# Layer norm scales in pairs, an input tile and the query weights in halves, and key weights before value weights

### Which function is being tuned?

```python
def attn(x):                               # x: (B, L, D) = (16, 2048, 1024)
    h = layernorm(x) * norm_w + norm_b
    q, k, v = split(h @ qkv_w.T + qkv_b)   # each (B, L, D)
    w = softmax(einsum('ncq,nck->nqk', q, k * L ** -0.5), axis=2)   # D x D
    a = einsum('nqk,nck->ncq', w, v)
    return a @ proj_w.T + proj_b + x

x = x + attn(layernorm(x))
x = x + ffn(layernorm(x))     # 1024 -> 4096 -> 1024, with a GELU in 2^-8 steps
```

### What was edited?

It acts on the first sequence alone. Tile 1 of the input is loaded in two column halves, as tile 0 already was. From tile 2 to tile 13, `std` and `finish_stats` work on two tiles at a time, after the statistics of the tile that follows the pair; the tiles 0, 1, 14 and 15 and the second sequence go one by one. The query weights come in four loads, of the left column half rows 0 to 3 and 4 to 7 and then of the right one, and `t1_tile` waits for each by itself. The key weights are loaded ahead of the value weights, and the bias sums of the value weights move from the query products to the softmax.

```diff
+TOKEN_GROUPS = [[0], [1]] + [[g, g + 1] for g in range(2, 14, 2)] + [[g] for g in range(14, 32)]
+GROUP_OF = {g: k + 1 for k, tiles in enumerate(TOKEN_GROUPS) for g in tiles}
...
-            for t in range(1, 16):
+            s.dma_start(out=xin[1][:, 0:512], in_=xs[128:256, 0:512]).then_inc(d_xin[1], 16)
+            s.dma_start(out=xin[1][:, 512:1024], in_=xs[128:256, 512:1024]).then_inc(S["d_half1"], 16)
+            for t in range(2, 16):
                 s.dma_start(out=xin[t][:], in_=x_tile(t)).then_inc(d_xin[t], 16)
...
-            s.wait_ge(d_wv[0], 32)
+            s.wait_ge(d_wk[0], 32)
             s.dma_start(out=nbb[:], in_=nbb_h).then_inc(S["d_nbb"], 16)
...
                 for j in range(8):
-                    if b == 0 and h == 0 and d == 7:
-                        t.wait_ge(d_wq[j // 4], 32)
+                    if b == 0 and i % 8 == 0 and j % 4 == 0:
+                        t.wait_ge(d_wq[2 * h + j // 4], 16)
...
             def finish_stats(g):
-                v.wait_ge(S["a_sd"], g + 1)
-                v.reciprocal(out=sr[:, g:g + 1], in_=sd[:, g:g + 1]).then_inc(S["v_sr"], 1)
-                v.wait_ge(S["v_sr"], g + 1)
-                v.tensor_scalar(out=nms[:, g:g + 1], in0=mv[:, g, 0:1], scalar1=sr[:, g:g + 1], scalar2=-1.0,
-                                op0=ALU.mult, op1=ALU.mult).then_inc(S["v_nms"], 1)
+                k, n = GROUP_OF[g], len(TOKEN_GROUPS[GROUP_OF[g] - 1])
+                v.wait_ge(S["a_sd"], k)
+                v.reciprocal(out=sr[:, g:g + n], in_=sd[:, g:g + n]).then_inc(S["v_sr"], 1)
+                v.wait_ge(S["v_sr"], k)
+                v.scalar_tensor_tensor(out=nms[:, g:g + n], in0=mv[:, g:g + n, 0], scalar=-1.0, in1=sr[:, g:g + n],
+                                       op0=ALU.mult, op1=ALU.mult).then_inc(S["v_nms"], 1)
...
             stats(1)
             finish_stats(1)
-            for g in range(2, 17):
-                if g < 16:
-                    stats(g)
-                if g >= 3:
-                    finish_stats(g - 1)
+            stats(2)
+            for g in range(3, 15, 2):
+                stats(g)
+                stats(g + 1)
+                finish_stats(g - 1)
+            stats(15)
+            finish_stats(14)
+            finish_stats(15)
...
             for i in range(1, 12, 2):
                 t1_evict(0, i)
-                if i == 5:
-                    bias_v(0)
-                elif i == 7:
+                if i == 7:
                     mean_evict(0)
-                    bias_v(1)
-                    bias_v(2)
-                elif i == 9:
-                    bias_v(3)
             columns(0, XB[0][3])
-            bias_v(4)
             t1_evict(0, 13)
-            bias_v(5)
-            bias_v(6)
             residual_scales(0)
             t1_evict(0, 15)
             first_rows(0)
+            def beside_scores(qt):
+                if qt == 0:
+                    last_rows(0)
+                else:
+                    bias_v(qt - 1)
+
             for qt in range(8):
-                softmax_tile(0, qt, lambda: last_rows(0) if qt == 0 else bias_v(7) if qt == 1 else None)
+                softmax_tile(0, qt, lambda: beside_scores(qt))
+            bias_v(7)
             bias_v_rows()
...
             def std(g):
-                a.wait_ge(S["v_st"], g + 1)
-                a.activation(out=sd[:, g:g + 1], in_=mv[:, g, 1:2], func=AF.Sqrt, bias=ceps2[:],
+                n = len(TOKEN_GROUPS[GROUP_OF[g] - 1])
+                a.wait_ge(S["v_st"], g + n)
+                a.activation(out=sd[:, g:g + n], in_=mv[:, g:g + n, 1], func=AF.Sqrt, bias=ceps2[:],
                              scale=float(1.0 + EPS)).then_inc(S["a_sd"], 1)
...
-            for g in range(2, 17):
-                if g < 16:
-                    std(g)
-                if g >= 3:
-                    normalise(g - 1)
+            for g in range(2, 14, 2):
+                std(g)
+                normalise(g)
+                normalise(g + 1)
+            std(14)
+            std(15)
+            normalise(14)
+            normalise(15)
...
             def load_wq(i):
-                g_.dma_start(out=pair(wq, i), in_=wq_h[i]).then_inc(d_wq[i // 2], 16)
+                h, j = i // 2, 4 * (i % 2)
+                g_.dma_start(out=wq[:, j:j + 4, 512 * h:512 * (h + 1)],
+                             in_=wq_h[i].rearrange("p (a b) -> p a b", a=4)).then_inc(d_wq[i], 16)
...
             for k in range(7, 11):
                 accumulate(0, [k])
-                load_wv(k - 7)
+                load_wk(k - 7)
             for k in range(11, 15):
                 accumulate(0, [k])
-                load_wk(k - 11)
+                load_wv(k - 11)
```

More of the change, by code:

```diff
@@ L208, in bank16 @@
             return pf[:, 512 * i:512 * (i + 1)].bitcast(BF16)
-        names = ["d_const", "d_nwb", "d_nbb", "d_rows", "d_pb", "d_b2", "d_ms", "d_w2b", "d_half",
+        names = ["d_const", "d_nwb", "d_nbb", "d_rows", "d_pb", "d_b2", "d_ms", "d_w2b", "d_half", "d_half1",
                  "pe_g", "pe_mt", "pe_tr", "pe_t1", "pe_sum", "pe_mv", "pe_s", "pe_m", "pe_n", "pe_rb", "pe_out",
@@ L227, in build_program @@
         d_mrow = [E(nc.semaphore(f"d_mrow{i}")) for i in range(4)]
-        d_wq = [E(nc.semaphore(f"d_wq{i}")) for i in range(2)]
+        d_wq = [E(nc.semaphore(f"d_wq{i}")) for i in range(4)]
         d_wk = [E(nc.semaphore(f"d_wk{i}")) for i in range(2)]
@@ L724, in stats @@
                 for h in range(2):
-                    if g == 0 and h == 1:
-                        v.wait_ge(S["d_half"], 16)
+                    if g <= 1 and h == 1:
+                        v.wait_ge(S["d_half1" if g else "d_half"], 16)
                     v.bn_stats(out=bn[g % 2][:, h, :], in_=src[:, 512 * h:512 * (h + 1)]
@@ L1057, in std @@
             def std(g):
-                a.wait_ge(S["v_st"], g + 1)
-                a.activation(out=sd[:, g:g + 1], in_=mv[:, g, 1:2], func=AF.Sqrt, bias=ceps2[:],
+                n = len(TOKEN_GROUPS[GROUP_OF[g] - 1])
+                a.wait_ge(S["v_st"], g + n)
+                a.activation(out=sd[:, g:g + n], in_=mv[:, g:g + n, 1], func=AF.Sqrt, bias=ceps2[:],
                              scale=float(1.0 + EPS)).then_inc(S["a_sd"], 1)
             def normalise(g):
-                a.wait_ge(S["v_nms"], g + 1)
+                a.wait_ge(S["v_nms"], GROUP_OF[g])
                 if g < 16:
                     a.wait_ge(d_xin[g], 16)
+                    if g == 1:
+                        a.wait_ge(S["d_half1"], 16)
                     src = xin[g]
@@ L1442 @@
     com = dict(
-        wq_h=pairs(qkv_w[0:D].T), wk_h=pairs(qkv_w[D:2 * D].T), wv_h=pairs(qkv_w[2 * D:3 * D]), p_h=pairs(p.T),
+        wq_h=f32(qkv_w[0:D].T.reshape(2, 4, 128, 2, 512).transpose(3, 0, 2, 1, 4)).reshape(4, 128, 2048),
+        wk_h=pairs(qkv_w[D:2 * D].T), wv_h=pairs(qkv_w[2 * D:3 * D]), p_h=pairs(p.T),
         w1_h=pairs(w1.reshape(4, 2, 128, 8, 512).transpose(3, 0, 2, 1, 4)),
```

### Where does the old version spend its time?

One profiled execution on the slowest core, in us unless ns is written; L12 is line 12 of the kernel. 1 busy time (PEld: TensorE's weight loads), 2 busy tenths in 40 slices (PEclk: granted clock), 3 DMA queues, 4 the chain that ended last, 5 costly groups with the idle time before them and its releaser, 6 DMA issues.

```text
span 1336.7 us, 21838 instructions; the slowest of 8 cores (1331.9 to 1336.7 us)
## 1 busy us (share of the span) xinstructions
PE 1304.0 (98%) x6114; PEld 595.9 (45%) x6238; DVE 1029.7 (77%) x1687; ACT 815.1 (61%) x1303; POOL 574.3 (43%) x413
## 2 busy tenths in 40 slices
PE   6999999999999799999999999999999999999998
PEld 3444454444444344444444444444444444444443
DVE  7465745733257798988998898898889889889884
ACT  5336634715147788676666666666666666766760
POOL 5624677548047201344344444344343444343440
PEclk9999999999999899999999999999999999999999
DMA  9996578699969895200210120030031022002003
GB/s 279 170 234 169 161 188 260 254 228 241 192 165 320 164 170 88 79 33 17 79 56 25 48 80 16 30 101 30 17 87 56 17 56 72 17 32 77 19 17 111
DMA packets 85131, 148.87 MB, mean 111 GB/s; under 512 B 40684, under 2 KB 40716, under 8 KB 85012
## 3 DMA queue, kind: packets, MB, share of 16 engines
q1 hardware_dynamic: 78100, 122.30, 30.8%
q0 software_dynamic: 6912, 25.17, 11.8%
HBM read 122.25 MB, written 41.96 MB: 123 GB/s over the span
## 4 chain that ended last, share of the span: by engine, by line
PE 89%; DMA 4%; DVE 2%; issue 2%; ACT 1%; POOL 1%; SPq 0%; DVEq 0%; ACTq 0%; POOLq 0%
PE pf L639 32%; PE pf L669 16%; PE pf L652 16%; PE pf L526 5%; PE pf L415 4%; PE pf L442 4%; PE pf L470 3%; PE pf L510 3%; PE pf L379 2%; DMA z2scr<-z2b 2%; DMA wq<-wq_h 1%; PE pf L491 1%; DMA w2a<-w_h 1%; POOL acc L1280 1%; PE pf L460 1%
## 5 line engine op out<-in xcount | busy, mean ns | idle before, releaser
L1406 POOL TENSOR_TENSOR gb<-gb,ga 128x512 f32<-128x512 f32 x224 | 321.3, 1434 | 473.5 <-ACT gb L1186 473.5
L1006 DVE SCALAR_TENSOR_TENSOR rbits<-ga,gb 128x512 int32<-128x512 f32 x256 | 285.6, 1115 | 0.4
L1176 ACT ACTIVATE kb<-pf,b1x 128x512 int32<-128x512 f32 x256 | 175.0, 683 | 170.0 <-PE pf L639 169.2
L652 PE MATMUL pf<-w2a,yt 128*128 128x512 bf16 x1004 | 254.6, 380 | 9.1 <-DMA w2a<-w_h 7.7
L669 PE MATMUL pf<-w2b,yt 128*128 128x512 bf16 x1004 | 250.2, 379 | 1.2
L639 PE MATMUL pf<-z2cmB,w 128*128 128x512 bf16 x1003 | 240.2, 379 | 1.1
L639 PE MATMUL pf<-z2cmA,w 128*128 128x512 bf16 x1003 | 240.0, 381 | 1.1
L1001 DVE SCALAR_TENSOR_TENSOR gb<-rbits,gb 128x512 f32<-128x512 int32 x256 | 230.6, 901 | 0.1
L1185 ACT ACTIVATE ga<-kb 128x512 f32<-128x512 int32 x256 | 159.9, 625 | 88.9 <-DVE rbits L1006 88.3
L1186 ACT ACTIVATE gb<-kb,c 128x512 f32<-128x512 int32 x256 | 181.6, 709 | 0.0
L983 DVE TENSOR_SCALAR rbits<-kb 128x512 int32<-128x512 int32 x256 | 111.4, 435 | 82.0 <-ACT kb L1176 80.4
(11 more groups left out here) (108 smaller groups left out, 1096.1 us busy)
## 6 DMA issues: line engine op xcount, KB each, us to landing
ring<-xs SPq DMA_DIRECT2D x48, 512.0 KB, 6.5
ring<-xt_h SPq DMA_DIRECT2D x32, 512.0 KB, 12.9
x1scr<-xo SPq DMA_DIRECT2D x32, 512.0 KB, 5.2
xh<-x1scr SPq DMA_DIRECT2D x64, 256.0 KB, 2.7
ys<-xh SPq DMA_DIRECT2D x64, 256.0 KB, 2.0
z2scr<-z2b SPq DMA_DIRECT2D x32, 256.0 KB, 3.8
w<-w_h POOLq DMA_DIRECT2D x16, 512.0 KB, 14.1
xin<-xs SPq DMA_DIRECT2D x15, 512.0 KB, 13.8
```

Source lines behind the costliest of these rows:

```text
L652: mm = t.matmul(bank(tt), y_tile(c, ft, tt), w2[0][:, ft, :], start=(ft == 0), stop=(ft == 31))
L1006: v.scalar_tensor_tensor(out=rbits[n % 5][:], in0=ga[n % 3][:], scalar=256.0, in1=gb[n % 3][:], op0=ALU.mult, op1=ALU.add).then_inc(S["v_h ...
L1176: a.activation(out=kb[n % 3][:], in_=bank(h_bank(n)), func=AF.Identity, bias=b1x[:, n % 32:n % 32 + 1], scale=256.0).then_inc(S["a_k"], 1)
L1406: g_.tensor_tensor(out=gb[n % 3][:], in0=gb[n % 3][:], in1=ga[n % 3][:], op=ALU.subtract).then_inc(S["g_d"], 1)
```

### What were the times without the change?

| | |
|---|---|
| time, median of 3 runs | 1337.24 us (1337.14 to 1337.36) |
| span of the profiled execution, slowest core | 1336.7 us (the page has no other time of it) |
| spans of the 8 cores | 1331.9 to 1336.7 us |
| TensorE busy with matmuls | 1304.0 us, 98% of the span |
| VectorE, ScalarE, GpSimd busy | 1029.7, 815.1, 574.3 us |
| chain that ended last | TensorE 89%, DMA 4%, VectorE 2%, issue 2% |
| TensorE's granted clock, slowest core | 0.996 |

### Faster or slower?

Slower: a run takes 1.7% more time than it did.

The changed kernel takes 1360.0 us (median of 4 runs, 1359.2 to 1363.2), the kernel before 1337.2 us; the ratio is 1.017, with a 95% interval of 1.0158 to 1.0183. It is 22.8 us slower, where 1.2 us less had been forecast. Some executions ran slow at a lower clock on part of the cores; the times told here are those of the others, and where few are left the spans of the profiled execution's eight cores are given beside them.

The account below looks back on a forecast made before the run. TensorE was taken as the limit to the end, with gains only before 50 us: 0.5 us from the pairs and 0.8 us from the query weights, about 1.3, taken as 1.2 us: 1336.0 us, 8 in 10 between 1334.5 and 1337.7 us.

Parts of the forecast that it names:

- Query weights in column halves: the first products need half the bytes, so a wait of 0.82 us goes.: At the first query products: TensorE's wait of 0.82 us for query weights goes, counted as 0.8 us off.
- The pairs make VectorE faster than TensorE.: After tile 4 of the first sequence: VectorE outpaces TensorE, but TensorE is already nearly fully busy, which leaves 0.5 us.
- Tile 2 comes about 0.5 us later, since its scale now waits for tile 4: First sequence: tile 2 starts about 0.5 us after its 16.08 us and TensorE waits there; around tile 4 nothing is gained.
- a late landing of tile 5: Slower side: a late tile 5 delays tile 4 by 1.5 us or more; with TensorE's slow rate too, about 1338.5 us.
- Tile 1 in halves: up to 1 us.: At tile 1, VectorE idles 1.04 us and TensorE 1.21 us before its products; up to 1 us of that goes.
- Key weights first and the bias sums' new place change nothing.: From 58 to 80 us TensorE is busy 21.84 of 22.00 us, so neither move frees anything it waits for.
- Sum: 1.2 us less.: Whole kernel: 0.5 and 0.8, about 1.3 us off, passed on to the end; taken as 1.2 us, giving 1336.0 us.

### Why was the prediction wrong?

The forecast was 1336.0 us (8 in 10 between 1334.5 and 1337.7 us), no change that matters; the kernel took 1360.0 us. The main cause is one that it never looked at: **the query weights' loads, cut so that each writes four pieces of 512 numbers in each partition instead of one of 2048, hold GpSimd up while it hands them over.** GpSimd stood still 18.3 us, its additions and the token means behind them came 18 us late, and TensorE waited 14.05 us for the means, then worked about 1.8 us longer under a slow clock: together 15.9 us of the 21.4 us between the two profiled spans. Put alone into the kernel before, these loads make it slower by a factor of 1.0119 (16 us), with a wait of 15.71 us; with the same four loads in one piece each the standing still and the wait are gone. The second cause is the instruction that forms the shift of the layer norm. It became a scalar_tensor_tensor with two tensor inputs, which beside GpSimd's additions lasts until the addition ends (up to 2.07 us for an instruction of 0.16 us), and with it the second sequence loses another 6.1 us: the stretch of TensorE's work in which it happens takes 31.2 us in all four kernels with the old instruction and 37.0 to 38.5 us in all four with the new one. With both undone the kernel takes as long as before, at a ratio of 1.0009 (0.9997 to 1.0021).

By the medians of eight cores' spans, the loads alone add 17.5 us (1351.9 against 1334.4), the new shift in the changed kernel without these loads adds 9.9 us (1346.9 against 1337.0), and the whole change 22.1 us (1356.5 against 1334.4), not 27.4 us: while GpSimd stands still it doesn't hold up the shift (0.16 us in the changed kernel, against 1.31 us beside an addition). The kernels ran on different chips, where the kernel before differs by about 1 us, so these sizes hold to about that.

Point by point:

- *Query weights in column halves: the first products need half the bytes, so a wait of 0.82 us goes.* The wait did go. The step that failed is that nothing else was priced. The loads were counted in bytes at their landing and not in pieces at the engine that hands them over, and that engine had work for TensorE behind them. Before, GpSimd had its means done 4.0 us ahead of their use (57.32 and 61.33 us); a delay of 18 us there could not stay hidden. The profile before held a warning in GpSimd's own timeline: with nothing named that it waited for, it already stood still 4.08 and 6.32 us before two hand-overs of the projection's loads, where nothing urgent was behind them, and 1.52 and 0.72 us before two of the key weights', which had the means behind them.
- *The pairs make VectorE faster than TensorE.* They remove a reciprocal and a shift for every second tile, as said, but the new shift is another instruction, and that it might take longer was left out of the sum. Alone in the kernel before, in place of the tensor_scalar of 0.21 us and without pairs, it costs 28 us. This term had the wrong sign, not the wrong size. It reaches the second sequence too, where there are no pairs at all, since both sequences share the function. With the old shift kept, the pairs do win: from tile 2's first matmul to the first query product TensorE takes 29.4 to 29.8 us in seven of eight cores, where it took 30.9 us before.
- *Tile 2 comes about 0.5 us later, since its scale now waits for tile 4.* The direction was right; in the changed kernel's slowest core it starts at 17.26 us instead of 16.08 us, 1.2 us late, since of the 1 us that tile 1 should have given back only 0.3 us came. TensorE's longer idle (3.10 us) is followed by a granted clock of 0.68 in the stretch from 16 to 20.3 us, where it was 1.00 before. The prediction had named this slow rate only on the slower side, behind a late landing of tile 5; that landing did not come, for tile 5's statistics ran at 15.74 us without idle before them. The later tile 2 also makes GpSimd's additions later and so the loads behind them: with the query weights loaded in whole rows and the shift as before, their hand-over begins at 30.85 to 32.13 us in the eight cores, where it was 29.20 to 30.41 us, and five cores wait for query weights by 1.6 to 3.6 us.
- *Tile 1 in halves: up to 1 us.* VectorE's wait fell from 1.04 to 0.69 us and TensorE's from 1.21 to 1.05 us; the size was too high.
- *Key weights first and the bias sums' new place change nothing.* This held: they are in both kernels that take as long as the kernel before.
- *Sum: 1.2 us less.* With the two costs taken out (halves of the query weights in one piece a load, the shift as before), the ratio is 1.0000 (0.9989 to 1.0011). A gain of 0.0009 lies within that interval; it is not shown. The trace says where the terms went: the first query product starts at 47.3 us at the median of the eight cores, as before, so what the pairs win behind tile 2 goes into its later start; and the wait for query weights, which is gone in all eight cores, had been there in only three of them before, by 0.2 to 0.8 us.

The Trainium skill bears on the second cause. Its page "SBUF — State Buffer", in the section "SBUF: two separate sides", says that VectorE and GpSimd share a pair of ports as an exclusive lock, which a VectorE instruction with two inputs from on-chip memory needs too, against a GpSimd instruction that reads there, and that the loser waits for the whole instruction. The traces agree: 2.06 us for the shift beside an addition of 2.12 us, 0.21 us for the tensor_scalar, which takes the second number as a scalar of each partition, in all 32 tiles beside the same additions. The runs show the instruction; that it is its second input and nothing else about it, they do not separate. On the first cause, the page "DMA: Bandwidth & Descriptors", in the section "SWDGE vs HWDGE vs iDMA", says that GpSimd computes the descriptors of its loads itself and appends them to rings that the DMA engines drain. An engine that stands still when more pieces are waiting than there is room for would fit that, but this is argued and not shown: no run here measured how much room there is.

What stays open: the bound itself, and whether it goes by the number of pieces or by their length. In the kernel before, five loads in one piece a partition (four of the query and the first of the value weights) went out within 5 us without a halt; with four pieces a partition the second load waited 6.8 us, nearly until the first had landed (6.0 to 7.4 us a load). So, if it goes by the number, the bound lies somewhere around one to two loads of four pieces a partition, an estimate from these rows. Whether the small scratch memory that the program sets aside for these loads sets it was not tried.

### What carries over to other kernels?

Count a load of GpSimd's queue in contiguous pieces of its target as well as in bytes, and look at what stands behind it in GpSimd's program: handing it over can hold up computation that another engine needs. If halves are wanted, lay the target out so that each half is one run; the order of arrival then costs nothing. Before swapping a tiny VectorE instruction for one with a second tensor input, see what GpSimd does at that moment: here 0.2 us became as long as GpSimd's addition (2.06 us), and with one such instruction a tile the two fell into step at 3.73 us a tile, of which TensorE's matmuls fill 1.9 us.

### What did the runs show of the hardware that was not expected?

- Handing over a load of query weights (512 KB) took GpSimd 0.54 to 0.75 us with one piece in each partition and 0.74 to 0.97 us with four. By these records, which are rough for GpSimd, the loss is not in the hand-over itself but in the standing still before it (5.5 to 8.1 us each).
- With only one load of four pieces a partition in hand (30 to 50 us of the changed kernel) the DMA engines were busy 0.59 to 0.64 of the time at 96 to 99 GB/s, against 1.00 to 1.03 at 159 to 168 GB/s with several queued in the kernel before. Each load landed faster (6.2 us at the median against 12.8 us) and all four later (57.5 us, from the last hand-over at 51.47 us and its 6.0 us at least, against 48.7 us, from the last hand-over at 31.4 us and the longest landing of 17.3 us; both are estimates).
- Two costs of one change were not additive: 17.5 and 9.9 us made 22.1 us.
- The shift with two inputs can also wait while GpSimd hands over loads, not only while it adds: with the halves in one piece a load it started at 32.49 us, during the hand-over of 31.46 to 33.80 us, and lasted 1.46 us, until 33.95 us; the other seven cores show the same, 1.45 to 1.46 us. With the new shift alone in the kernel before, a shift that began late in that hand-over lasted until the addition behind it had ended too, 2.78 to 2.79 us in all eight cores.
- It does not always wait for a hand-over: in the changed kernel, where GpSimd stood still between the loads, a shift at 38.50 us during the hand-over of 38.49 to 39.25 us took 0.16 us, and five other cores show the same. What decides between the two stays open.
